# Last chunk of far keys of long query tiles: indirect DMA in place of one-hot matmuls

**Profile.** One profiled execution on the slowest core, in us unless ns is written; L12 is line 12 of the kernel. 1 busy time (PEld: TensorE's weight loads), 2 busy tenths in 40 slices (PEclk: granted clock), 3 DMA queues, 4 the chain that ended last, 5 costly groups with the idle time before them and its releaser, 6 DMA issues. The chain is left out here.

```text
span 1236.5 us, 26826 instructions
## 1 busy us (share of the span) xinstructions
PE 1117.2 (90%) x8622; PEld 900.2 (73%) x8622; DVE 1018.3 (82%) x2024; ACT 693.9 (56%) x1773; POOL 569.6 (46%) x953
## 2 busy tenths in 40 slices
PE   5999999999667789798998998989968999999998
PEld 4788888887355567587777776868756788888886
DVE  7799999999477787988887889874327899999998
ACT  5655555555435556656556665565756555555554
POOL 4233343342234646766557677477734233332331
PEclk9999999999756889899999999999977999999999
DMA  2567667765021111110111111011001667677764
GB/s 55 118 143 161 146 140 157 153 144 117 27 47 38 38 38 38 37 39 5 38 39 38 36 40 38 5 39 39 4 10 27 142 141 160 143 144 157 153 141 97
DMA packets 87482, 101.12 MB, mean 82 GB/s; under 512 B 57760, under 2 KB 71264, under 8 KB 79456
## 3 DMA queue, kind: packets, MB, share of 16 engines
q1 hardware_dynamic: 86336, 99.41, 36.3%
q10 hardware_dynamic: 1056, 0.52, 0.2%
HBM read 97.40 MB, written 2.51 MB: 81 GB/s over the span
## 5 line engine op out<-in xcount | busy, mean ns | idle before, releaser
L355 ACT ACTIVATE silu_f<-bank 128x512 f32<-128x512 f32 x264 | 158.2, 599 | 246.3 <-PE bank L528 246.1
L245 POOL CAST whi_f<-raw_f 128x256 fp32r<-128x256 f32 (+1 forms) x132 | 77.6, 588 | 356.1 <-issue 266.7
L526 PE MATMUL bank<-xhi_f,whi_f 128*128 128x512 f32 x528 | 209.9, 398 | 5.8 <-DVE act_f L446 4.4
L528 PE MATMUL bank<-xhi_f,wlo_f 128*128 128x512 f32 x528 | 209.5, 397 | 0.0
L527 PE MATMUL bank<-xlo_f,whi_f 128*128 128x512 f32 x528 | 208.4, 395 | 0.0
L466 DVE TENSOR_TENSOR alo_f<-act_f,ahi_f 128x512 fp32r<-128x512 f32 x264 | 197.9, 750 | 0.4
L461 DVE TENSOR_TENSOR act_f<-gated_f,mask_f 128x512 f32<-128x512 f32 x256 | 182.8, 714 | 17.6 <-DVE gated_f L449 5.9
L449 DVE TENSOR_TENSOR gated_f<-silu_f,bank 128x512 f32<-128x512 f32 x256 | 174.6, 682 | 13.9 <-PE bank L528 10.7
L364 ACT ACTIVATE ahi_f<-act_f 128x512 fp32r<-128x512 f32 x264 | 165.0, 625 | 10.1 <-DVE act_f L446 5.9
L1170 DVE TENSOR_SCALAR hot<-idxb,keyno 128x1024 f16<-128x1024 f16 x256 | 154.1, 645 | 0.0
L925 POOL TENSOR_TENSOR P<-P,small 128x416 f32<-128x416 f32 (+1 forms) x64 | 57.0, 891 | 184.7 <-DVE small L1194 182.4
(11 more groups left out here) (187 smaller groups left out, 2054.0 us busy)
## 6 DMA issues: line engine op xcount, KB each, us to landing
mask_f<-mask_dram_f SPq DMA_DIRECT2D x124, 512.0 KB, 5.8
idxb<-idx_dram SPq DMA_DIRECT2D x60, 256.0 KB, 3.6
raw_f<-n_ffn_expert_gate_k_dram SPq DMA_DIRECT2D x64, 64.0 KB, 5.8
raw_f<-in_ffn_expert_up_k_dram SPq DMA_DIRECT2D x64, 64.0 KB, 5.5
raw_f<-n_ffn_expert_down_k_dram SPq DMA_DIRECT2D x64, 64.0 KB, 5.2
cwin<-cpad SPq DMA_DIRECT2D x80, 16.0 KB, 1.8
mask_dram_f<-weightT_f SPq DMA_DIRECT2D x4, 256.0 KB, 3.1
out_dram<-xs SPq DMA_DIRECT2D x4, 256.0 KB, 2.7
```

The source lines that it names most:

```text
L355: act_e.activation(silu[m % 2][:, :], gate_ps[m % 2][:, :], ACT.Silu).then_inc(silu_done, 1)
L526: pe.matmul(out, whi[slot][:, i, :], hi, start=first, stop=False)
L528: return pe.matmul(out, wlo[slot][:, i, :], hi, start=False, stop=last)
```

**Timings so far.**

| | before |
|---|---|
| time, median of 3 runs | 1237.81 us (1236.6 to 1240.68) |
| the profiled execution's own time | 1238.3 us |
| its span | 1236.5 us |
| TensorE (PE) busy | 1117.2 us, 90% |
| VectorE (DVE) busy | 1018.3 us, 82% |
| ScalarE (ACT) busy | 693.9 us, 56% |
| GpSimd (POOL) busy | 569.6 us, 46% |
| mean granted TensorE clock | 0.938 |

**Reference program.**

```python
def _forward(x, W_dkv, W_uk, W_uv, W_dq, W_uq, W_qr, W_kr, W_out, idx_wq, idx_wk, idx_w, raw_delta):
    c_kv = x @ W_dkv                                   # (2, 1024, 32)
    q_i = (x @ idx_wq).reshape(B_, L_, N_IDX_HEAD, D_HEAD)
    k_i = x @ idx_wk
    s_i = jax.nn.relu(jnp.einsum('bthd,bsd->bths', q_i, k_i))
    I = jnp.einsum('bths,h->bts', s_i, idx_w)
    I = jnp.where(local[None], jnp.inf, I)             # the last 64 keys are always taken
    I = jnp.where(causal[None], -jnp.inf, I)
    _, idx = jax.lax.top_k(I, kk)                      # kk = 96: 64 local and 32 far keys
    key_c = (c_kv @ W_uk)[bi, idx].reshape(B_, L_, kk, N_HEAD, D_HEAD)
    value = (c_kv @ W_uv)[bi, idx].reshape(B_, L_, kk, N_HEAD, D_HEAD)
    ...
    kr_sel = (x @ W_kr)[bi, idx]
    key_r = _pope(kr_sel, angles_k[None, None, :, :])  # softplus, then a rotation by rank
    ...
    attn = jax.nn.softmax(scores.astype(jnp.float32), axis=-1).astype(v.dtype)
    out = jnp.einsum('bhlk,bhlkd->bhld', attn, v)
    return out @ W_out

x = x + 0.5 * ffn(layernorm(x))      # 64 experts, top 8
x = x + attention(layernorm(x))      # _forward
x = x + 0.5 * ffn(layernorm(x))
```

**Change tried.** For the tiles with place(n)[1] of 4 or more (8 of 16), chunk 3 leaves the one-hot path. VectorE writes the row numbers of the picked keys as 32-bit integers, SyncE stores them in DRAM and loads them back with one row number per partition for each of eight groups, and GpSimd issues eight indirect DMAs, each of which fetches 128 rows of 256 bytes of a table in DRAM (ktab, stored once) straight into G. Two are issued in each of the steps 0 to 3; the rotation of chunk 3 moves from step 3 to step 4. The rest of the tiles and chunks are as before.

```diff
--- before.py
+++ after.py
@@ -658,6 +658,24 @@
     return range(4) if place(n)[1] else range(LOCAL // 32, 4)
 
 
+FETCHED, FIRST_LONG = 3, 4
+
+
+def fetched(n, p):
+
+    return p == FETCHED and place(n)[1] >= FIRST_LONG
+
+
+def hot_chunks(n):
+
+    return [p for p in chunks(n) if not fetched(n, p)]
+
+
+def long_tiles(n):
+
+    return sum(place(j)[1] >= FIRST_LONG for j in range(n))
+
+
 def key_tiles(n, p):
 
     return range(place(n)[1] + (p >= 2))
@@ -678,7 +696,7 @@
 def plan():
 
     a_tasks = [("xT", c) for c in range(NC)] + [("kiT", c) for c in range(NC)]
-    v_tasks, c_tasks = [], []
+    v_tasks, c_tasks, h_tasks = [], [], []
     for i in range(-4, NT):
         n, nn, m = i + 1, i + 2, i + 4
         for p in range(5):
@@ -689,8 +707,10 @@
             if i >= 1 and p == 1:
                 v_tasks.append(("out", i - 1))
             if 0 <= n < NT and p in chunks(n):
+                c_tasks.append((n, p))
+            if 0 <= n < NT and p in hot_chunks(n):
                 v_tasks += [("gather", n, 2 * p + g) for g in range(2)]
-                c_tasks.append((n, p))
+                h_tasks.append((n, p))
             if i == -1 and p == 4:
                 a_tasks += [("keyT", c) for c in range(NC)]
             if p == 3 and 0 <= nn < NT:
@@ -711,7 +731,7 @@
                 a_tasks += [("GT", tile, 2 * chunk + g) for g in range(2)]
     a_tasks.append(("ctx", NT - 1, PAIRS_B - 1))
     v_tasks.append(("out", NT - 1))
-    return tuple({k: u for u, k in enumerate(tasks)} for tasks in (a_tasks, v_tasks, c_tasks))
+    return tuple({k: u for u, k in enumerate(tasks)} for tasks in (a_tasks, v_tasks, c_tasks, h_tasks))
 
 
 def _attn_constants():
@@ -744,13 +764,15 @@
 def attn_phase(nc, x, x_out, const, banks, setup):
 
     ctx = ExitStack()
-    A_AT, V_AT, C_AT = plan()
+    A_AT, V_AT, C_AT, H_AT = plan()
     ident, identb = const["ident"], const["identb"]
     wiq, wdq, wik, wkv, wab, wvo = setup.wiq, setup.wdq, setup.wik, setup.wkv, setup.wab, setup.wvo
     trig, qtrig, scale = setup.trig, setup.qtrig, setup.scale
     idxw, late, early, smask, keyno = setup.idxw, setup.late, setup.early, setup.smask, setup.keyno
     cpad = nc.dram_tensor("cpad", (B, 64 + L, C), F32, kind="Internal").ap()
     idx_dram = nc.dram_tensor("idx_dram", (2, 128 * FAR), FP16, kind="Internal").ap()
+    ktab = nc.dram_tensor("ktab", (B * L, 64), F32, kind="Internal").ap()
+    row_dram = nc.dram_tensor("row_dram", (2, 1024), mybir.dt.uint32, kind="Internal").ap()
     RA, RV = banks[0:5], banks[5:8]
 
     def sb(name, shape, dt):
@@ -785,6 +807,8 @@
         best = sb("best", [128, 4, 8], F32)
         which = sb("which", [128, 4, 8], mybir.dt.uint16)
         idx16 = [sb(f"idx16_{i}", [128, FAR], FP16) for i in range(2)]
+        row32 = [sb(f"row32_{i}", [128, FAR], mybir.dt.uint32) for i in range(2)]
+        rows = [sb(f"rows{i}", [128, 8], mybir.dt.uint32) for i in range(2)]
         G = [sb(f"G{i}", [128, GROUPS, 64], F32) for i in range(2)]
         tmp = [sb(f"tmp{i}", [128, 8, Q4], F32) for i in range(4)]
         muq = [sb(f"muq{i}", [128, HEADS, R], F32) for i in range(2)]
@@ -816,6 +840,9 @@
         win_loaded = [sem(f"win_loaded{i}") for i in range(2)]
         head_loaded = [sem(f"head_loaded{i}") for i in range(B)]
         g_rotated = sem("g_rotated")
+        ktab_stored, row_stored, row_loaded = sem("ktab_stored"), sem("row_stored"), sem("row_loaded")
+        row_picked = sem("row_picked")
+        far_fetched = [sem(f"far_fetched{i}") for i in range(2)]
         q_rotated = sem("q_rotated")
         biased = sem("biased")
         high_out = sem("high_out")
@@ -851,6 +878,8 @@
                         sp.dma_start(cpad[b, 64:64 + L, :].rearrange("(n p) c -> p n c", p=128),
                                      val[:, TILES * b:TILES * (b + 1), 0:C]).then_inc(cstored, 16)
                 if i == -1:
+                    sp.wait_ge(val_ready, 1)
+                    sp.dma_start(ktab.rearrange("(n p) d -> p n d", p=128), val[:, :, :]).then_inc(ktab_stored, 16)
                     sp.wait_ge(cstored, 64)
                 if 0 <= n < NT:
                     if n >= 2:
@@ -871,10 +900,21 @@
                     sp.dma_start(idx_dram[m % 2, :].rearrange("(p r) -> p r", r=FAR),
                                  idx16[m % 2][:, :]).then_inc(idx_stored, 16)
                     sp.wait_ge(idx_stored, 16 * (m + 1))
-                    for p in chunks(m):
-                        before = [j for j in range(m) if p in chunks(j)]
+                    if fetched(m, FETCHED):
+                        u = long_tiles(m)
+                        sp.wait_ge(row_picked, u + 1)
+                        sp.dma_start(row_dram[u % 2, :].rearrange("(p r) -> p r", r=FAR),
+                                     row32[u % 2][96:128, :]).then_inc(row_stored, 16)
+                        sp.wait_ge(row_stored, 16 * (u + 1))
+                        if u >= 2:
+                            sp.wait_ge(far_fetched[u % 2], 128 * (u // 2))
+                        sp.dma_start(rows[u % 2][:, :], row_dram[u % 2, :].rearrange("(g p) -> p g", p=128),
+                                     allow_slow_non_contiguous=True
+                                     ).then_inc(row_loaded, 16)
+                    for p in hot_chunks(m):
+                        before = [j for j in range(m) if p in hot_chunks(j)]
                         if before:
-                            sp.wait_ge(hot_ready, C_AT[(before[-1], p)] + 1)
+                            sp.wait_ge(hot_ready, H_AT[(before[-1], p)] + 1)
                         part = slice(1024 * p, 1024 * (p + 1))
                         sp.dma_start(idxb[:, part], idx_dram[m % 2, part].partition_broadcast(128)).then_inc(
                             idx_loaded[p], 16)
@@ -911,8 +951,25 @@
                 rotate(dst, muq[n % 2], qtrig, TILES * k + place(n)[1], HEADS).then_inc(q_rotated, 1)
                 pool.wait_ge(q_rotated, 2 * n + k + 1)
 
+            def fetch(n, at):
+
+                u = long_tiles(n)
+                if at == 0:
+                    pool.wait_ge(ktab_stored, 16)
+                    pool.wait_ge(row_loaded, 16 * (u + 1))
+                    if n >= 2:
+                        pool.wait_ge(a_filled, A_AT[("ctx", n - 2, PAIRS_B - 1)] + 1)
+                for g in (2 * at, 2 * at + 1):
+                    pool.indirect_dma_start(G[n % 2][:, 8 * FETCHED + g, :], None, ktab[:, :],
+                                            bass.IndirectOffsetOnAxis(rows[u % 2][:, g:g + 1], 0)
+                                            ).then_inc(far_fetched[u % 2], 16)
+
             def far_keys(n, p):
-                pool.wait_ge(v_emptied, V_AT[("gather", n, 2 * p + 1)] + 1)
+                if fetched(n, p):
+                    u = long_tiles(n)
+                    pool.wait_ge(far_fetched[u % 2], 128 * (u // 2 + 1))
+                else:
+                    pool.wait_ge(v_emptied, V_AT[("gather", n, 2 * p + 1)] + 1)
                 g = G[n % 2][:, 8 * p:8 * p + 8, C:]
                 rotate(g, g, trig, 2 * TILES, 8).then_inc(g_rotated, 1)
                 pool.wait_ge(g_rotated, C_AT[(n, p)] + 1)
@@ -950,8 +1007,12 @@
                 for p in range(5):
                     if i >= 0 and p < 4:
                         divide(i, p)
-                    if n < NT and p in chunks(n):
+                    if n < NT and p in hot_chunks(n):
                         far_keys(n, p)
+                    if n < NT and p < 4 and fetched(n, FETCHED):
+                        fetch(n, p)
+                    if n < NT and p == 4 and fetched(n, FETCHED):
+                        far_keys(n, FETCHED)
                     if n < NT and p in (1, 2):
                         queries(n, p - 1)
 
@@ -1067,7 +1128,7 @@
                 for p in range(5):
                     if i >= 0 and p < 4:
                         exps(i, p)
-                    if 0 <= n < NT and p in chunks(n):
+                    if 0 <= n < NT and p in hot_chunks(n):
                         if p == chunks(n)[0] and n >= 2:
                             act.wait_ge(a_filled, A_AT[("ctx", n - 2, PAIRS_B - 1)] + 1)
                         high_parts(n, p)
@@ -1159,12 +1220,20 @@
                         dve.wait_ge(idx_stored, 16 * (i - 1))
                     dve.tensor_copy(idx16[i % 2][:, :], which[:, :, :].rearrange("p a k -> p (a k)")).then_inc(
                         picked, 1)
+                    if fetched(i, FETCHED):
+                        u = long_tiles(i)
+                        if u >= 2:
+                            dve.wait_ge(row_stored, 16 * (u - 1))
+                        dve.tensor_scalar(row32[u % 2][:, :], which[:, :, :].rearrange("p a k -> p (a k)"),
+                                          L * place(i)[0], None, ALU.add).then_inc(row_picked, 1)
 
             def one_hot(i, p, part):
 
                 tiles = [j for j in key_tiles(i, p) if j // 2 == part]
```

(12 more changed lines are left out.)

**Effect.** Change in run time: +2.1%.

The changed kernel takes 1263.61 us (median, 1262.16 to 1265.85) against 1237.62 us for the kernel before in the same comparison: ratio 1.0213, 95% interval 1.0188 to 1.0239, so 26 us slower. The direction was forecast, and the time lies within the forecast range (1223 to 1273 us), but the size was not met: 10 us were forecast.

What follows compares the result with a forecast made beforehand. No engine was taken to bound the kernel alone: TensorE, VectorE and GpSimd take turns on a path through each query tile. The sum -28 + 35 + 3 = +10 us gave 1248 us, 0.8% slower, range 1223 to 1273 us.

Steps and rivals of the forecast that it cites:

- extra integer pass: On VectorE, for chunk 3's row numbers in the eight long tiles: about 3 us added in all.
- GpSimd's idleness misleads: Of GpSimd's 165 us of waiting for the inversion, the long waits lie at one end of the tile.
- only the four middle fetches cost: Fetches of the first and fourth steps are hidden; the four between push the next divisions back, 4.4 us a tile.
- The price, 35 us: On GpSimd, four unhidden fetches at an estimated 1.1 us each: 4.4 us a tile, 35 us in eight tiles.
- The saving, 28 us: Last steps of a tile: most of TensorE's removed time, 3 us a tile, and a little of VectorE's leave the path.
- The store and load of row numbers: The index store and the new loads have more than a step of slack.
- The other side, 1213 us at a cheap fetch: Fetch costs GpSimd half a microsecond, TensorE's queued work meets the delay, nearly all 28 us kept; faster by over 0.3%: 0.22.

**Why the change costs 26 us and not the 10 forecast.**

The forecast was -28 us for the removed one-hot work, +35 us for the fetches and +3 us for an extra integer pass on VectorE, +10 us in sum; +26 us were measured.

**The main cause.** GpSimd, busy for only 46% of the span, is the pacing engine of two steps of every tile but the last: in the trace of the kernel before, it never waits just before the third or the fourth softmax division of these 15 tiles. Between the second and the fourth it rotates keys and queries. The change puts four fetches of 1.29 us each into that chain in eight of the tiles. With those four left out and the other four kept, the changed kernel took 1226.4 us; with none, 1225.9 us; with all eight, 1263.6 us. Added alone to the kernel before, all eight fetches a tile cost 35 us. The work that the change removes gives back only about 11 us.

**That GpSimd's idleness misleads, and that only the four middle fetches cost: right.** GpSimd is idle for more than half of the span, but, so the forecast, not where four of the eight fetches stand. It read this from the timeline of one tile, in which GpSimd waited 8.57 and 4.02 us before the first two divisions and never between the next ones. The two outer pairs of fetches, in the first and the fourth step, were free within the noise (0.6 us between the medians with and without them).

**The price, 35 us: right in sum, partly by luck.** It was formed as 32 fetches at an estimated 1.1 us. In the trace a fetch holds GpSimd for 1.29 us from start to start, 41 us for 32. With the fetches added alone, the intervals from the second to the fourth division grew by just that, 41.1 us. In the changed kernel they grew by 35.4 us (36 us by the ratio of whole times), because the removed work made them shorter: without any fetch they were 3.3 us shorter than before. In one tile, between the third and the fourth division, two of GpSimd's passes took 1.69 and 1.70 us in place of 2.24 and 2.28, while VectorE was busy for 0.76 us in place of 8.16. So the estimate of a fetch was too low, and an effect that the forecast did not have made up for it; some 2 us of the difference stay open. The Trainium skill, "DMA: Bandwidth & Descriptors", section "SWDGE vs HWDGE vs iDMA", says that descriptors of DMAs issued from GpSimd are computed by software on GpSimd itself; by that rule a fetch is work of this engine and not only a transfer. The trace agrees: the instruction takes 0.99 us of GpSimd's time and holds back its next pass. The rows themselves landed 2.5 us after issue (median), and GpSimd waited for them only 12.7 us in all.

**The saving, 28 us: wrong, and it is the step that failed.** The forecast let 3 us of TensorE's time leave the path in each of eight tiles, 24 us, and a little of VectorE's. It had the two the wrong way round. With 22 us of exactly these matmuls taken out of the kernel before, and nothing else changed, the time stayed the same (ratio 0.9992, 0.9974 to 1.001). With 26 us of the comparisons taken out alone it fell by 9.5 us, most of it in stretches where VectorE's comparisons stood ahead of its index scores. Both together, without fetches, gave 11 us. So the sum was in fact -11 + 36, close to the 26 us measured, and not -28 + 35 + 3. The timeline of the kernel before stood against this step of the forecast: in one tile, TensorE's gather of chunk 3 (2.41 us from 652.96 us of the span) lies between the second and the third division (649.18 and 657.15 us), where GpSimd ran without a wait and TensorE already waited 0.66 us for it, so a shorter gather could only make that wait longer. It went from 0.66 to 2.42 us with the matmuls alone removed and to 5.76 us with the whole change. The forecast called this stretch GpSimd's for the cost and TensorE's for the saving.

**The clock fell too, but that it cost time is not shown.** After the 2.42 us wait, eight transposes of gathered rows took 1.91 us, where they took 1.04 us before. In the changed kernel the granted clock between the third and fourth division of the same tile was 0.67, where it had been 1.00. The forecast had left this out. But GpSimd paced that stretch too, and with the matmuls alone removed the time between the two divisions didn't grow (7.63 us, 8.43 before). The Trainium skill, "TensorE: Matmul & The Clock Gate", section "Part 1: The HAM clock gate (the "warmup" mystery)", says that the clock has just two levels, half and full; the two durations of the same work, 1.84 to 1, are near that.

**The store and load of row numbers and the extra integer pass: no cost seen.** The forecast gave 3 us to the pass. The kernel without fetches kept the pass, the stores and loads and the waits, and its 11 us of gain equal what the removal of the comparisons brought alone within 2 us. Each of the two gains is known to about 5 us, so 3 us for the pass are not ruled out.

**The other side, 1213 us at a cheap fetch, is not there at any price of the fetch.** The forecast named this time for a fetch of half a microsecond and nearly all of the 28 us kept. Even with no fetch at all the kernel took 1225.9 us, since the gain that it relied on wasn't there.

**What would place the fetches better** is only half answered: four in the first and four in the fourth step took 1249.5 us, 14 us less than the change, but still 0.9% more than before, because the first step has about 4 us of room for 5.2 us (GpSimd waited 4.02 us for its end in one tile), and because the rotation behind the last four fetches made TensorE wait for rotated rows, 12.7 us in all.

**What to carry to other kernels.**

Ask of every step which engine passes through it without a wait, and use the same answer for what is added and for what is removed: work removed from an engine that then waits for another in that step brought nothing here, and the pacing engine can be one that is busy for less than half of the span. An indirect DMA is also an instruction of GpSimd, here 1.29 us for 128 rows, and belongs where that engine waits, with the work behind it counted too. Test removed and added work separately; here -11 and +35 us add up to 24 of the 26 us measured.

**What the runs showed of the hardware.**

A fetch of 128 rows of 256 bytes took GpSimd 0.94 to 1.36 us (median 0.985), with 0.3 us before the second of a pair, and landed 2.3 to 4.4 us after issue (median 2.5). TensorE's granted clock fell to its lower level at the end of a wait of 2.42 us: the matmuls that came next ran at 0.50 (1.91 us in place of 1.04 for eight). In one stretch with VectorE busy for 0.76 us in place of 8.16, GpSimd's passes over four tiles of 128 x 128 took 1.69 us in place of 2.24; that the one causes the other was not tested by itself. Removing work from TensorE lowered its mean clock: between 485 and 905 us of the span it was 0.95 before and 0.93 with 352 matmuls removed.
